# Moving a scan's output products, keeping base rows on chip and scattering expert rows in a two-layer transformer kernel

**Profile.** The page is one execution under the profiler, slowest core; times in us unless marked ns, Lnnn a source line. Parts: engine busy times, 40 slices in busy tenths (PEclk is TensorE's granted clock), DMA queues, the critical chain, the costliest instruction groups (busy, mean ns, idle before and its releaser), DMA issues.

```text
span 1934.3 us, 28776 instructions; the slowest of 8 cores (1896.4 to 1934.3 us)
## 1 busy us (share of the span) xinstructions
PE 1813.0 (94%) x9351; PEld 865.8 (45%) x9533; DVE 898.1 (46%) x1637; ACT 413.5 (21%) x638; POOL 523.7 (27%) x646
## 2 busy tenths in 40 slices
PE   5989999999999999999999989987899999999758
PEld 2534444444444444444444434433455555555323
DVE  5375555555523455555522685532344444444112
ACT  4542222222111222222200421100122222222000
POOL 1124121111100011111100220054555554553363
PEclk9999999999999999999999999999999999999979
DMA  9882588787777578888597999699676686673776
GB/s 233 165 224 112 116 132 127 117 130 114 127 175 166 108 120 123 121 122 124 81 199 160 154 133 134 74 313 315 226 216 207 176 302 194 158 253 107 251 217 215
DMA packets 121854, 325.87 MB, mean 168 GB/s; under 512 B 37808, under 2 KB 38192, under 8 KB 116464
## 3 DMA queue, kind: packets, MB, share of 16 engines
q0 software_dynamic: 76960, 216.45, 58.3%
q1 hardware_dynamic: 42448, 103.38, 15.7%
q10 hardware_dynamic: 2304, 4.20, 0.7%
HBM read 567.00 MB, written 112.98 MB: 352 GB/s over the span
## 4 chain that ended last, share of the span: by engine, by line
PE 81%; DMA 5%; DVE 4%; another core or an unknown queue 4%; issue 3%; ACT 1%; SPq 0%; POOL 0%; DVEq 0%; ACTq 0%; POOLq 0%
PE ps L1459 74%; DMA based<-xz 3%; PE ps L1463 3%; PE ps L1889 2%; DMA xt<-x 1%; PE ps L1913 1%; DVE ht L1189 1%; DMA xz<-x1d 0%; PE ps L1737 0%; DMA w13s<-w13d,widx 0%; DVE bt L1453 0%; PE ps L1472 0%; DVE hs L970 0%; DVE lnst L865 0%
## 5 line engine op out<-in xcount | busy, mean ns | idle before, releaser
L1459 PE MATMUL ps<-xta,strm 128*128 128x512 bf16 x2007 | 480.0, 379 | 3.2 <-DVE xt L993 1.1
L1459 PEld LDWEIGHTS ps<-xta,strm 128*128 128x128 bf16 x2048 | 200.2, 98 | 242.3 <-issue 1.5
L1459 PE MATMUL ps<-w13s,xgt 128*128 128x512 bf16 x1237 | 297.0, 383 | 7.1 <-DMA w13s<-w13d,widx 4.3
L1111 DVE TENSOR_TENSOR qt<-ps,wbc 128x512 bf16<-128x512 f32 x256 | 177.1, 692 | 195.3 <-PE ps L1463 148.2
L765 ACT ACTIVATE sil<-ps 128x512 bf16<-128x512 f32 x256 | 152.9, 597 | 450.0 <-PE ps L1463 249.1
L1459 PE MATMUL ps<-wds,act 128*128 128x512 bf16 x998 | 225.0, 379 | 1.4
L494 POOL DMA_DIRECT2D strm<-strm x128 | 68.1, 539 | 528.1 <-PE ps L1459 509.4
L1459 PEld LDWEIGHTS ps<-w13s,xgt 128*128 128x128 bf16 x1264 | 117.7, 98 | 121.2 <-issue 10.5
L1459 PE MATMUL ps<-w2s,aet 128*128 128x512 bf16 x606 | 147.9, 379 | 3.7 <-DVE aet L1444 1.6
L1459 PEld LDWEIGHTS ps<-wds,act 128*128 128x128 bf16 x1024 | 98.9, 98 | 115.2
L1116 DVE TENSOR_TENSOR mt<-qt,sil 128x512 bf16<-128x512 bf16 x256 | 109.0, 426 | 63.7 <-DVE qt L1111 33.6
(11 more groups left out here) (243 smaller groups left out, 1959.0 us busy)
## 6 DMA issues: line engine op xcount, KB each, us to landing
strm<-strm POOLq DMA_DIRECT2D x128, 304.0 KB, 6.4
w13d<-w POOLq DMA_DIRECT2D x64, 512.0 KB, 9.7
yd<-ye SPq DMA_DIRECT2D x79, 256.0 KB
w2d<-w POOLq DMA_DIRECT2D x32, 512.0 KB, 65.7
xt<-x SPq DMA_DIRECT2D x22, 512.0 KB, 19.4
xf<-xad SPq DMA_DIRECT2D x16, 512.0 KB, 5.5
wds<-wd POOLq DMA_DIRECT2D x32, 256.0 KB, 8.1
x1d<-xf SPq DMA_DIRECT2D x16, 512.0 KB, 4.7
```

Source lines behind the costliest of these rows:

```text
L1111: dv.up(e.tensor_tensor(qt[s][:, :], PS[2 + b][:, :], wbc[s][:, t], OP.mult), f"q{s + 1}", u, g)
L1459: return e.matmul(dst, lhsT, rhs, start=start, stop=stop)
```

**Timings so far.**

- time, median of 3: 1937.92 us (1936.48 to 2063.06)
- the profiled execution: time, and span of its slowest core: 1935.93 us, 1934.3 us
- spans of cores 0 to 7: 1923.0, 1932.6, 1934.3, 1929.3, 1899.0, 1906.2, 1899.6, 1896.4 us
- PE busy: 1813.0 us (94%)
- DVE, ACT, POOL busy: 898.1, 413.5, 523.7 us
- software DMA queue (POOL's): 216.45 MB, 58.3% of the 16 engines' span
- hardware DMA queue (SP's and ACT's): 103.38 MB, 15.7%
- HBM: 352 GB/s over the span
- PE's longest wait from 1000 us on: 19.6 us, for DVE's adding up of output rows
- chain that ended last: PE 81%, DMA 5%, DVE 4%

**Reference program.**

```python
# x: [8, 2048, 1024]; layer 0 (state-space block and low-rank expert FFN) is not touched by the change
xn = _layernorm(x)
# layer 1, "attention": a linear recurrence
x_b = jnp.einsum('btd,ed->bte', xn, b_w) + b_b
h   = scan(lam * h + (1.0 - lam) * x_b)          # over the 2048 tokens
attn = jnp.einsum('btd,ed->bte', h_all, c_w) + c_b
# layer 1, FFN: 16 experts, 4 of them for a token, and one shared expert
weights, indices = _gate(xn, gate_w)             # softmax, 2 of 4 groups, top 4
a = silu(xn @ w1[e]) * (xn @ w3[e])              # 1024 -> 512
y = sum over the chosen e of  c[t, e] * (a @ w2[e])
z = (silu(xn @ ws1) * (xn @ ws3)) @ ws2          # 1024 -> 1024 -> 1024
out = x + attn + y + z
```

**Patch.** The scan's output products of a token block now follow the shared expert's product of the same block and accumulate in the same PSUM bank, so that both lie ahead of the expert loop; their weights `cw` are loaded there, in two halves. Of the 16 blocks of base sums, odd ones stay in SBUF (`bt`), even ones go to DRAM and come back during the expert loop. The bias is added by DVE, no longer by POOL. The normed rows are loaded once per token block (`kx`) and scattered four times into a new DRAM tensor `xsd` in sorted order, in 64 scatters and 15 more of zero rows for the padding, most of them during the shared expert's products; the expert loop then reads its input tiles by plain DMA. Each tile's result is scattered by POOL to its place in token order (`yd`, 4 slots for each token; padding rows are skipped). The tail reads those by plain DMA of 1 MB a block on ACT's queue, 12 blocks deep, adds the four rows on PE and the base on DVE.

```diff
     w13d = dram("w13d", [2048, 8192], BF16)
     w2d = dram("w2d", [2048, 4096], BF16)
-    yd = dram("yd", [NB * 128, D], BF16)
+    yd = dram("yd", [4 * T, D], BF16)
+    xsd = dram("xsd", [LANES * LROWS * 128, D], BF16)
...
-        xz = [sb(f"xz{i}", 112 + 4 * i if i < 4 else 144.5 + 4 * i, 1024, F32) for i in range(8)]
+        xz = [sb(f"xz{i}", (112, 116, 179, 183)[i], 1024, F32) for i in range(4)]
+        kx = [sb(f"kx{i}", (199.25, 201.25, 193.5)[i], 1024) for i in range(3)]
+        cw = [sb(f"cws{j}", (120, 24)[j], 4096) for j in range(2)]
...
+        xg = [sb(f"xg{i}", (199.25, 201.25, 24, 26)[i], 1024) for i in range(4)]
-        ye = [sb(f"ye{i}", 122 + 2 * i, 1024) for i in range(3)]
-        cw = sb("cws", 160.5, 8192)
-        rw = [[sb(f"rw{i}_{j}", (128 + 8 * i if i < 3 else 8 + 8 * i) + 2 * j, 1024) for j in range(4)] for i in range(6)]
-        bt = [sb(f"bt{i}", 179 + 4 * i if i < 4 else 199.25 if i == 4 else 76 + 4 * i if i < 11 else 4 * i - 44, 1024, F32)
-              for i in range(16)]
+        ye = [sb(f"ye{i}", 122 + 2 * i if i < 3 else 193.5, 1024) for i in range(4)]
+        rw = [sb(f"rw{i}", (0, 128, 152, 96)[i % 4] + 8 * (i // 4), 4096) for i in range(12)]
+        bt = [sb(f"bt{i}", 64 - 32 * (i % 2) + 4 * (i // 2), 1024, F32) for i in range(16)]
...
             return blk if blk < 15 else 4
+        def zbank(blk, h):
+            return (0, 2, 6, 4)[blk % 4] + h
...
+                def kx_load(blk):
+                    i = blk % 3
+                    if blk >= 3:
+                        e.wait_ge(kxs[i].s, kxs[i].at(blk - 3, 3))
+                    kxl[i].up(e.dma_start(out=kx[i][:, :], in_=xn1d[blk * 128:(blk + 1) * 128, :]), blk)
                 def xz_load(blk):
-                    i = blk % 8
-                    if blk >= 8:
-                        e.wait_ge(bss[i].s, bss[i].at(blk - 8))
-                    xzl[i].up(e.dma_start(out=xz[i][:, :], in_=x1d[blk * 128:(blk + 1) * 128, :]), blk)
+                    xzl[blk % 4].up(e.dma_start(out=xz[blk % 4][:, :], in_=x1d[blk * 128:(blk + 1) * 128, :]), blk)
+                def rows_in(n):
+                    b = n % LANES * LROWS + n // LANES
+                    xgl[n % 4].up(e.dma_start(out=xg[n % 4][:, :], in_=xsd[b * 128:(b + 1) * 128, :]), n)
+                for i in range(2):
+                    e.wait_ge(xns[i].s, xns[i].at(14 + i))
+                for blk in range(3):
+                    kx_load(blk)
                 e.wait_ge(dv.s, dv.at("scan", 7))
-                for blk in range(4):
-                    xz_load(blk)
-                e.wait_ge(pe.s, pe.at("inv"))
-                for blk in range(4, 8):
-                    xz_load(blk)
+                xz_load(0)
+                xz_load(1)
+                for blk in range(3, 15):
+                    kx_load(blk)
+                e.wait_ge(dv.s, dv.at("tables"))
+                xz_load(2)
+                xz_load(3)
                 for blk in range(16):
                     e.wait_ge(dv.s, dv.at("base", blk, 1))
-                    bss[blk % 8].up(e.dma_start(out=based[blk * 128:(blk + 1) * 128, :], in_=xz[blk % 8][:, :]), blk)
-                    if 1 <= blk and blk + 7 < 16:
-                        xz_load(blk + 7)
-                def bt_load(blk):
-                    btl[blk].up(e.dma_start(out=bt[blk][:, :], in_=based[blk * 128:(blk + 1) * 128, :]), blk)
-                for i in range(8):
-                    e.wait_ge(bss[i].s, bss[i].at(8 + i))
-                for n in range(NB):
-                    b = n % LANES * LROWS + n // LANES
-                    e.wait_ge(ac.s, ac.at("ye", n))
-                    e.wait_ge(dv.s, dv.at("ye", n))
-                    yds[n % 3].up(e.dma_start(out=yd[b * 128:(b + 1) * 128, :], in_=ye[n % 3][:, :]), n)
-                    if n in (40, 44, 48, 52, 56):
-                        bt_load((n - 40) // 4)
-                    if NB - 4 <= n < NB - 1:
-                        for blk in range(4 * (n - NB) + 21, min(4 * (n - NB) + 25, 16)):
-                            bt_load(blk)
+                    if blk % 2 == 0:
+                        bss[blk // 2 % 2].up(e.dma_start(out=based[blk * 128:(blk + 1) * 128, :], in_=xz[blk % 4][:, :]), blk)
+                    if 1 <= blk and blk + 3 < 16:
+                        if blk % 2:
+                            e.wait_ge(bss[blk // 2 % 2].s, bss[blk // 2 % 2].at(blk - 1))
+                        xz_load(blk + 3)
+                    if blk == 2:
+                        kx_load(15)
+                    if blk == 12:
+                        e.wait_ge(xps.s, xps.at(14))
+                        for i in range(3):
+                            e.wait_ge(kxs[i].s, kxs[i].at(13 + (i + 2) % 3, 3))
+                        rows_in(0)
+                        rows_in(1)
+                rows_in(2)
+                rows_in(3)
+                for i in range(2):
+                    e.wait_ge(bss[i].s, bss[i].at(12 + 2 * i))
+                for n in range(4, NB):
+                    e.wait_ge(pe.s, pe.at("xgt", n - 4))
+                    rows_in(n)
+                    if 8 <= n < 40 and n % 4 == 0:
+                        blk = n // 2 - 4
+                        btl[blk].up(e.dma_start(out=bt[blk][:, :], in_=based[blk * 128:(blk + 1) * 128, :]), blk)
                 for blk in range(16):
                     e.wait_ge(dv.s, dv.at("out", blk, 1))
                     ots.up(e.dma_start(out=out[blk * 128:(blk + 1) * 128, :], in_=bt[blk][:, :]), blk)
...
@@ -552,15 +582,19 @@
                 e.wait_ge(ac.s, ac.at("xn1", 15))
                 e.wait_ge(x1s[1].s, x1s[1].at(15))
                 cast_load(rcl, trib[:, :], dI["tri"], 0)
-                while done < len(pieces) - 10:
+                while done < len(pieces):
                     cast_expert(done)
                     done += 1
                 e.wait_ge(dv.s, dv.at("scan", 7))
                 for j in range(4):
                     cast_load(s2l, ws2[:, j * 2048:(j + 1) * 2048], dI["ws2"][:, j * 2048:(j + 1) * 2048], j)
-                while done < len(pieces):
-                    cast_expert(done)
-                    done += 1
+                def cw_load(j):
+                    for q in range(2):
+                        lo = j * 4096 + q * 2048
+                        cast_load(cwl, cw[j][:, q * 2048:(q + 1) * 2048], dI["cw"][:, lo:lo + 2048], j, q)
+                cw_load(0)
                 def index(n):
                     b = n % LANES * LROWS + n // LANES
...
-                def rows_in(n):
+                def rows_out(n):
                     b = n % LANES * LROWS + n // LANES
-                    if n >= 8:
-                        e.wait_ge(pe.s, pe.at("xgt", n - 8))
-                    xgl[n % 8].up(e.indirect_dma_start(
-                        out=xg[n % 8][:, :], out_offset=None, in_=xn1d[:, :],
-                        in_offset=bass.IndirectOffsetOnAxis(ap=inv[:, b:b + 1], axis=0)), n)
-                e.wait_ge(cbl.s, cbl.at(0))
+                    e.wait_ge(ac.s, ac.at("ye", n))
+                    e.wait_ge(dv.s, dv.at("ye", n))
+                    yds[n % 4].up(e.indirect_dma_start(
+                        out=yd[:, :], out_offset=bass.IndirectOffsetOnAxis(ap=sidx[:, b:b + 1], axis=0),
+                        in_=ye[n % 4][:, :], in_offset=None, bounds_check=last_slot, oob_is_err=False), n)
+                def sort_rows(j):
+                    if j >= 64:
+                        xps.up(e.indirect_dma_start(
+                            out=xsd[:, :], out_offset=bass.IndirectOffsetOnAxis(ap=padx[:, j - 64:j - 63], axis=0),
+                            in_=zrow[:, :], in_offset=None), j - 64)
+                        return
+                    blk, k = j // 4, j % 4
+                    if k == 0:
+                        e.wait_ge(kxl[blk % 3].s, kxl[blk % 3].at(blk))
+                    kxs[blk % 3].up(e.indirect_dma_start(
+                        out=xsd[:, :], out_offset=bass.IndirectOffsetOnAxis(ap=gidx[:, j:j + 1], axis=0),
+                        in_=kx[blk % 3][:, :], in_offset=None), blk, k)
+                po.up(e.memset(zrow[:, :], 0.0), "zrow")
+                e.wait_ge(dv.s, dv.at("pads"))
+                e.wait_ge(po.s, po.at("zrow"))
+                sorted_ = 0
+                for m in range(2, 32):
+                    e.wait_ge(pe.s, pe.at("sh1", m))
+                    for _ in range(1 + (m % 2 or m in (8, 16, 24, 30))):
+                        sort_rows(sorted_)
+                        sorted_ += 1
+                e.wait_ge(pe.s, pe.at("sh3", 31))
+                cw_load(1)
+                e.wait_ge(dv.s, dv.at("widx"))
+                e.wait_ge(cxl.s, cxl.at(len(pieces) - 1))
+                for n in range(2):
+                    weights13(n)
+                    weights2(n)
                 for blk in range(16):
-                    e.wait_ge(xzl[blk % 8].s, xzl[blk % 8].at(blk))
```

(217 more changed lines are left out.)

38 lines of the change are left out of this document (21 added, 17 removed), and 2 rows, old and new, of the table _SHAPES.

**Forecast.** PE was taken to bound the kernel where the change acts, except at the expert loop's start and in the tail, which would be bound by DMA. Sum: 1938 - 38 (tail) + 56 (products) - 9 (idle) = 1947 us, range 1908 to 1980 us.

**After the run.** The edit cost 3.1% of the run time.

The changed kernel takes 2040.19 us median of 4 runs (1986.65 to 2285.7), the kernel before 1939.62 us. The two others took 1986.65 and 2010.67 us; the ratio is 1.031, 95% interval [1.016, 1.046].

A forecast was written before the change was run, and what follows sets the result against it.

The forecast's parts named there:

- The tail is bound by DMA and is 38 us shorter: 89 us.: Tail after the last stored tile: 25.2 MB at about 310 GB/s take 81 us, plus about 8 us; 38 us less.
- The same 256 products come in ahead of the expert loop: plus 56 us.: Ahead of the expert loop: the scan's 256 output products leave the tail and add 56 us of PE there.
- Of 26 us in which PE idled ahead of the loop and at its start, 9 come back.: Middle, 150 us from 1250 on: PE idled 26 us waiting for base stores and expert weights; 9 us expected back.
- The scatters are some 75 us of DMA in engines that are already full.: Middle: 20.7 MB of scatters and 4.2 MB of loads are new, some 75 us of DMA; engines full from 1150 us.
- the second half of the scan's weights queues behind scatters: Middle, ahead of the expert loop: this weight load was said to queue behind scatters, with no time given.
- The expert loop keeps its pace.: Expert loop: its pace was claimed unchanged, with no term of its own in the sum.

**Why the prediction was wrong.**

The prediction was 1947 us, 9 us above the kernel before, in a range from 1908 to 1980 us; the ratio of 1.031 is about 60 us, so some 1998 us. The direction was right and the size wrong.

**Main cause.** The expert inputs' 79 scatters into sorted order cost the time. Without them (and the 16 loads that feed them) and with all the rest of the change kept, the kernel took 1.0017 [0.9987, 1.0047] of the time of the kernel before; with them 1.031. The wait that stands first comes from POOL issuing them one by one: 37 scatters of 1.24 us each lie in POOL's program between the moment at which the casts of expert weights have drained (1262 us) and the load of the second half of the scan's weights (1307.5 us). PE waits 56.1 us for it, and the granted clock is 0.65 and 0.70 on average in the two windows of 50 us from 1250 to 1350 us. With scatters that write next to nothing, the software queue moved 0.02 MB in 43 us and PE still waited 46 to 59 us; the time was 1.0198 [1.0157, 1.0239] of before. The Trainium skill, "DMA: Bandwidth & Descriptors", section "SWDGE vs HWDGE vs iDMA", says that descriptors of GpSimd's transfers are computed by software on that engine; the traces agree in so far as an empty scatter kept POOL busy for 0.98 us and a full one for 0.97 us, so that the time is POOL's own and not that of the bytes.

**What stands behind it.** The wait is not alone. With the load moved ahead of the 37 scatters it shrank from 53 to 7 us on the core that ended last, and PE waited 39 us there for base rows instead, which stood in SP's program behind loads that wait for scatters; the time was 2000 to 2004 us, hardly changed. So the wait for the weights, long as it is, isn't by itself what the kernel loses. With those loads moved from SP to ACT as well, the wait for base rows was gone, and PE waited 29 to 38 us on die 0 (cores 0 to 3) for the first sorted rows, which need the last scatter; the time was 1.020 [1.009, 1.031] of before.

What the bytes cost is not settled: empty scatters in the changed order came to 1.0198 against 1.031, which would be about 20 us of the 60, but the intervals, [1.0157, 1.0239] and [1.016, 1.046], overlap, and from the shared expert's end to the first expert result they took 178.5 us where full ones took 185.6 and 190.8, 7 to 12 us less. With both orders freed the same stretch took 175.9 us with full scatters, 147.3 us with empty ones and 129.7 us with none, the first two on dies without the slow stretch of the last section, and the three on three chips: there the bytes and POOL's issuing both count. With empty scatters and both orders freed the kernel was still at 1.016 [1.0096, 1.0224]. So the parts don't add up: each is a limit of some 17 to 60 us behind another, and only leaving out the scatters removed all.

Point by point:

- *The tail is bound by DMA and is 38 us shorter: 89 us.* Right, within 5 us, on the die that ended last. It took 93.8 us for 129.3, on die 0, 35.5 less, with the 16.8 MB and 8.4 MB forecast, at 311 GB/s for the 310 forecast; on die 1, whose tail was only 101.8 us before, it gave 10 us. PE does its 128 additions there in 46.4 us (core 1) and not in 28, mostly at the lower of its two clock levels (median matmul 631 ns for 379). That should cost little, since it waits 40.8 us for rows besides.
- *The same 256 products come in ahead of the expert loop: plus 56 us.* Right: 60.2 us busy for them, 60.8 before.
- *Of 26 us in which PE idled ahead of the loop and at its start, 9 come back.* Neither with the scatters nor without them. Without the scatters, the stretch from the shared expert's end to the last expert result went from 553.6 us (85.6 + 468.0) to 584.7 (129.7 + 455.0), 31 more, so 25 of the 56 us came back. With them it is 642.0 (185.6 + 456.4), 88 more where the sum had 47: PE's idle time there did not shrink by 9 us, it grew.
- *The scatters are some 75 us of DMA in engines that are already full.* This is the step that failed. It named the scatters' price as one of bytes, and then took it into the sum as nothing but a smaller give-back. (The 24.9 MB at its own rates are 80 us, and the engines were busy 0.73 to 1.01 of the time in the windows that it reads, so not full throughout.) What had to be priced was POOL's time and what waits behind it. The same kind of instruction takes 0.95 to 1.0 us of POOL in the kernel before, as in its 79 fetches of expert weights (from the page of before):

```profile
L574 POOL DMA_INDIRECT w13s<-w13d,widx x79 | 78.5, 994 | 138.1 <-PE ps L1459 127.9
```

With 67 scatters behind 1255 us that is over 60 us of POOL, and at the pace of 1.24 us measured in the changed kernel over 80, with a load that PE needs at once behind 37 of them. The sentence that the second half of the scan's weights queues behind scatters named the place, and gave it no time. 37 x 1.24 us plus 11 us to land are 57 us, against 56.1 measured.
- *The expert loop keeps its pace.* Nearly: 456.4 us for 468.0, the 12 us being waits at its start that are gone.

With the wait priced so, the sum is 1938 - 38 + 56 - 9 + 57 = 2004 us, where the two runs have 1987 and 2011 us. It is made afterwards, with a pace from the changed kernel, and it is right only for the order as changed: with the wait down to 7 us the same sum would give 1954 us, and the kernel took 2000 to 2004 us.

What stays open: how much of the hole would remain if POOL's issuing were faster, what the bytes cost by themselves, and what slows PE on one die (below). A ring of more than three tiles, or the casts moved out of the way of the first 12 scatters, which would let the others follow earlier, was not tried. Much earlier they can't be: their row numbers are known only at 1150 us, and the software queue is full of casts until about 1254 us.

**What to carry to other kernels.**

A row-wise transfer issued by software has two prices, its bytes and the time in which its engine does nothing else; ask what stands behind the burst in that engine's program, and in the programs of the engines that wait for it, and when the critical engine needs that. When a ring of a few tiles feeds the burst and the first scatters get stuck in a full queue, the rest of the burst comes only when that queue has drained (here 12 scatters at 1151 to 1168 us, the next at 1262 us). And where taking away one wait moves the time little, look for the next one in the same hole before calling the first the cause; the run with the whole feature left out tells its price.

**What the runs showed of the hardware that was not expected.**

In three variants PE fell to a crawl for 40 to 52 us with no wait that the profile shows ("issue"), on all four cores of one die and on none of the other: with the load of the scan's weights moved ahead of the burst of scatters on die 0 (cores 0 to 3), with the loads of normed rows moved from SP to ACT besides on die 1, and with both moves and scatters that write nothing on die 0. With the load behind 28 scatters it came on three cores of die 0 (10 to 26 us lost), and for 2 to 4 us on three cores of the changed kernel itself. Core 5 of the kernel with both moves and full scatters (start, us, what, idle before; then two windows as above: length, busy us, granted clock, DMA share, GB/s):

```profile
1291.18 0.38 PE L1551 MATMUL ps<-cws,ht 128*128 128x512 bf16 x1 [0.74 <-issue]
1294.07 0.59 PE L1551 MATMUL ps<-cws,ht 128*128 128x512 bf16 x1 [2.52 <-issue]
1295.53 0.59 PE L1551 MATMUL ps<-cws,ht 128*128 128x512 bf16 x1 [0.87 <-issue]
...
1280.00:1290.00 10.00, 10.00 (x48) 4.52 (x47) 1.11 (x1) 0.00 (x0) 7.84 (x9) 1.00 0.80 263
1295.00:1300.00 5.00, 1.17 (x2) 0.10 (x1) 0.69 (x1) 0.00 (x0) 3.92 (x5) 0.50 0.85 284
```

Single matmuls start mostly 1.5 to 3.6 us apart, at multiples of about 0.73 us (0.70 on other cores, 0.84 in the kernel with the load behind 28 scatters), amid groups of eight that wait for no semaphore. In the three variants it began 18 to 30 us after POOL had started its back-to-back scatters and, on eleven of the twelve cores, ended 4 to 13 us after POOL's run of instructions had. It came with empty scatters too, where on core 2 the DMA engines were busy only 0.21 to 0.22 of the time from 1295 to 1305 us. The granted clock was still 1.00 just before and fell to 0.50 in its course, so the low clock followed it. It cost 27 to 39 us of idle PE. From 1245 to 1440 us more than 5 us of it were seen only in kernels where POOL was issuing scatters while PE had work, and none in the kernel without scatters; but the other die had the same burst and no crawl. No run here tells what it is.
